# Another table of slots for two sixteen-head attentions in a four-layer gated cross-attention kernel

## The chip, the cores and the metric

The kernel is one program on one core of a Trainium2 chip. The metric is the device time of one execution in microseconds. The core has five engines with queues of their own that meet only through semaphores: TensorE (PE, matmuls and transposes; PEld is its weight load), VectorE (DVE), ScalarE (ACT), GpSimd (POOL) and SyncE (SP), which issues the DMAs.

## The reference

`x` is 16 batches of 112 rows by 256. Four layers follow one another, each a gated cross-attention to a context of 375 rows a batch and then a gated feed-forward:

```
x = x + tanh(g_xattn[l]) * attention_l(layernorm(x), ctx)
x = x + tanh(g_ffn[l])   * ffn_l(layernorm(x))
```

The attentions of layers 0, 1 and 2 have 16 heads of 16 columns:

```
q, k, v = rows @ wq, ctx @ wk, ctx @ wv          (layers 1 and 2 with biases)
dots    = q k^T / 4                              (layer 1: clipped to +-100, then masked)
out     = softmax(dots) v                        (per head), joined, @ wo + bo
```

Layer 3's attention has one head. The feed-forwards are two top-2 mixtures of eight experts, a dense eight-expert network and an FP4 one. The change touches the attentions of layers 0 and 2 alone, those without a clip.

## The kernel before, in words

The program runs in stages: attention, experts, attention, experts, attention, dense experts, one-head attention, FP4 network. `attention` is written once and called for layers 0, 1, 2. All scores are computed twice: once straight (L1279, queries on the partitions, "scores"), of which VectorE takes the maximum of each row (L1155), and once turned (L1294, "turned", keys on the partitions), which comes out with the maximum already subtracted, for the negated maximum is an extra row of the stacked queries. ScalarE takes the exponential of the turned scores (L865), and TensorE weighs the values with them (L1318, "weigh"). The value tile has a column of ones, so that the sum of the weights comes out too.

Work is skewed over batches. Body `i` runs for one batch at a time and holds parts of five: batch `i` has its turned scores (12 groups of 4 heads by a third of the keys), exponentials and 4 weighings; batch `i - 1` has its output: turned (L1216, `turn_weighed`), divided by the sums (L1098 and L1100, `divide`, gives `o`), turned back (L1222, `turn_back`), projected (L1230 and L1232, `project_out`), added to x (L1091) and its statistics taken; batch `i + 1` has its 16 straight scores, its maxima (turned by L1390, copied to `m_row` by ScalarE in L944 and spread over a diagonal by GpSimd in L834), and its values in three parts (L1202, copied in L953); batch `i + 2` has its rows turned (L1245, `rows`, copied to `xnT` in L890), its keys (L1202, high half copied in L905, low half in L1110) and its queries (L1371, copied to `qf` in L919 or L916, which GpSimd splits); batch `i + 3` has its norm (L933) and, in layer 0 alone, its context split in a high half (ScalarE, L871) and a low one (VectorE, L975). Bodies -3 to 4 and 11 to 16 are written out, 5 to 10 run in a loop of two.

The order inside a body comes from a table. Each body walks the slots 0 to 31 on every engine's queue, and an operation is issued on an engine when the walk reaches its slot; `PLANS[False]` (L477) is the table for layers 0 and 2, `PLANS[True]` for layer 1. Slots cost nothing and are not times: only the order in which one engine meets its own operations counts, and what each waits for. Within one slot TensorE's order is rows, keys, turned scores, turn_weighed, turn_back, project_out, queries, maxima, values, scores, weigh; ScalarE's is pv copy, xnT, key copies, exponentials, q copy, context, norm, oT, m_row, value copies; VectorE's is key low half, reduces, divide, update, statistics, context low half.

Names in the table: `turned`/`shift` are the slots of the 12 turned groups and of their exponentials, `scores` of the 16 straight scores and their reduces, `weigh` of the 4 weighings, `keys`, `low`, `k_out` of the keys and their two halves, `rows`, `xnT`, `q`, `q_out` of the query path, `values`, `v_out` of the value parts and their copies, `turn`, `divide`, `back`, `oT`, `out`, `update`, `stats` of the output path, `maxima`, `m_out` of the maxima, `split`, `split_low` of the context, `norm` of the norm, `pv` of the copy of what was weighed.

The waits that matter are few. A score waits for the reduce two before it (two banks), a turned group for the exponential two before it (two banks), weighing `n` for the three exponentials of its group. One bank, `misc`, serves rows, queries, turn_weighed, turn_back, project_out and maxima one after the other. The transposes of `turn_back` wait for `o`, `turn_weighed` for the copies of `pv` and `q`, the queries for `xnT`, and the keys of layer 0 for both halves of the context.

Of the kernel before, what the change touches and what calls it, by code (L numbers as in the profile page):

```python
# [459 lines left out]
class Plan:  # L460


    def __init__(self, turned, shift, scores, weigh, keys, low, rows, q, values, turn, divide, back, out, update, stats,
# [10 lines left out]


PLANS = {
    False: Plan(turned=[0, 2, 4, 6, 8, 10, 12, 14, 16, 18, 20, 22], shift=[0, 2, 4, 6, 8, 10, 12, 14, 16, 18, 20, 22],  # L477
                scores=[0, 0, 2, 4, 6, 8, 8, 11, 12, 14, 16, 17, 18, 18, 20, 22], weigh=[8, 23, 27, 27], keys=[0, 2],
                low=[2, 4], rows=0, q=3, values=[16, 20, 31], turn=7, divide=8, back=12, out=18, update=18,
                stats=[18, 23, 24], maxima=28, pv=2, split=26, split_low=22, norm=25, xnT=0, q_out=3, k_out=[0, 2],  # L480
                v_out=[16, 20, 31], oT=14, m_out=26),
    True: Plan(turned=[0, 2, 4, 6, 8, 10, 12, 14, 16, 18, 20, 22],
               shift=[2, 4, 6, 9, 10, 12, 14, 17, 18, 20, 23, 24],
               scores=[0, 1, 2, 4, 4, 9, 9, 10, 11, 13, 13, 15, 16, 17, 18, 19], weigh=[12, 14, 28, 30], keys=[1, 4],
               low=[0, 4], rows=6, q=7, values=[17, 20, 22], turn=11, divide=12, back=16, out=19, update=22,
               stats=[23, 26, 30], maxima=30, pv=0, split=30, split_low=16, norm=29, xnT=5, q_out=9, k_out=[1, 4],
               v_out=[17, 20, 25], oT=16, m_out=31),
}
ST_SLOTS = HG * KT
OPENING_KEYS = {0: [0], 2: [1]}  # L490
# [2237 lines left out]
```

## Time and profile before

| | us |
|---|---|
| median of 3 timed runs | 1390.16 (1388.1 to 1392.35) |
| profiled execution, its own time | 1392.13 |
| span of it, first to last instruction | 1390.4 |
| TensorE busy (matmuls) | 1325.5, 95% |
| VectorE busy | 1105.7, 80% |
| ScalarE busy | 693.2, 50% |
| GpSimd busy | 414.2, 30% |
| layer 0's attention | 45 to 265 |
| layer 2's attention | 797 to 1050 |

Busy time is the union of an engine's records. A matmul's record begins when it starts and its end is modelled, so records overlap; the distance between starts is what an instruction costs the engine. In the timeline, consecutive instructions of one group are merged in one row.

### The profile page before, as it was taken

Reading aid. Unit: us, or ns where it says so; the run is one execution under the profiler, and the core shown is the slowest. Engines: PE = TensorE matmul, PEld = TensorE weight load, DVE = VectorE, ACT = ScalarE, POOL = GpSimd, SP = SyncE. Lnnn points to the kernel's source line nnn. Section 1 sums busy time; section 2 is a strip of 40 time slices with the busy share of each in tenths; the row PEclk is TensorE's granted clock in tenths of the full one; section 3 lists DMA queues with packets and bytes.
Section 4 is the critical chain, followed back from the end, with each engine's and each line's share of the span. In section 5 each row is a group of like instructions: output and inputs, shape, how many; then the busy total and the mean of one; then the engine's idle time right before and its main releaser. Section 6 shows DMA issues by size and latency. Waiting matters only on the chain. (4 is left out here: it accounts for less than half of the span.)

```text
span 1390.4 us, 37331 instructions
## 1 busy us (share of the span) xinstructions
PE 1325.5 (95%) x12290; PEld 1011.5 (73%) x12290; DVE 1105.7 (80%) x3711; ACT 693.2 (50%) x1639; POOL 414.2 (30%) x580
## 2 busy tenths in 40 slices
PE   6899999999999999999999999999999999998998
PEld 5677888755667777777655578878878888986666
DVE  7788778678889988888778877677664886678997
ACT  3566667544345555555434356676663233442331
POOL 2333336534443444447134432332330000000000
PEclk9999999999999999999999999999999999999999
DMA  5544445331333333334011243333346451660000
GB/s 168 156 121 125 123 140 173 86 118 47 84 104 100 89 90 91 86 92 124 28 57 47 72 115 99 97 92 90 103 137 171 162 174 43 162 144 15 16 15 23
DMA packets 134460, 138.16 MB, mean 99 GB/s; under 512 B 38985, under 2 KB 121676, under 8 KB 134220
## 3 DMA queue, kind: packets, MB, share of 16 engines
q1 hardware_dynamic: 134332, 136.51, 34.5%
q8 instruction: 73, 1.20, 0.4%
q14 instruction: 55, 0.45, 0.1%
HBM read 100.98 MB, written 35.48 MB: 98 GB/s over the span
## 5 line engine op out<-in xcount | busy, mean ns | idle before, releaser
L1155 DVE TENSOR_REDUCE negm<-ps 112x1 f32<-112x375 f32 x512 | 260.2, 542 | 106.2 <-PE ps L1279 104.2
L1279 PE MATMUL ps<-kst,qst 96*112 96x375 f16 x768 | 230.0, 332 | 10.1 <-DMA qst<-q_split 5.1
L865 ACT ACTIVATE p<-ps 125x448 f32<-125x448 f32 x336 | 177.1, 543 | 107.8 <-PE ps L1307 71.7
L834 POOL TENSOR_TENSOR qst<-m_row,diag 16x448 f16<-16x448 f16 x128 | 130.1, 1044 | 281.7 <-ACT m_row L944 276.7
L1294 PE MATMUL ps<-qst,kst 112*125 112x224 f16 (+1 forms) x1152 | 209.0, 263 | 3.9 <-ACT p L865 2.3
L1294 PEld LDWEIGHTS ps<-qst,kst 112*125 112x125 f16 (+1 forms) x1152 | 145.7, 137 | 37.6 <-issue 8.7
L1808 PE MATMUL ps<-fw,xs_e 128*128 128x512 f16 x672 | 158.9, 379 | 0.0
L1139 DVE TENSOR_SCALAR ps<-ps 125x448 f32<-125x448 f32 x192 | 120.1, 629 | 29.5 <-PE ps L1294 29.3
L1151 DVE CUSTOM_DVE_ANT_0 with_mask<-ps,mask_add 112x375 f16<-112x375 f32 x256 | 134.4, 545 | 9.3 <-issue 7.8
L1279 PEld LDWEIGHTS ps<-kst,qst 96*112 96x112 f16 x768 | 96.0, 129 | 36.9 <-DVE negm L1155 12.9
L1202 PE MATMUL ps<-wkv_split,ctxT 128*125 128x256 f16 x864 | 118.9, 274 | 0.2 <-DVE ks L1110 0.2
L1202 PE MATMUL ps<-ctxT,wkv_split 128*128 128x375 f16 (+1 forms) x552 | 104.6, 326 | 8.8 <-DVE ctxT L975 8.2
L1808 PEld LDWEIGHTS ps<-fw,xs_e 128*128 128x128 f16 x672 | 65.6, 98 | 63.9
L834 POOL TENSOR_TENSOR mst<-m_row,mask_diag 32x448 f16<-32x448 f16 x64 | 64.1, 1029 | 156.4 <-ACT m_row L944 140.4
L1202 PEld LDWEIGHTS ps<-wkv_split,ctxT 128*125 128x125 f16 (+1 forms) x864 | 96.5, 136 | 2.5 <-issue 1.4
L865 ACT ACTIVATE p_a<-ps 125x448 f32<-125x448 f32 x144 | 78.1, 544 | 29.2 <-PE ps L1307 19.1
L1318 PE MATMUL ps<-p,v 125*32 125x112 f32 x2688 | 88.0, 264 | 0.0
L1202 PEld LDWEIGHTS ps<-ctxT,wkv_split 128*128 128x128 f16 x552 | 53.2, 98 | 38.6 <-issue 11.6
L1307 PE MATMUL ps<-mst,mask_add 128*125 128x448 f16 x192 | 70.9, 378 | 9.8 <-DVE ps L1139 6.9
L1318 PEld LDWEIGHTS ps<-p,v 125*32 125x32 f32 x2688 | 61.0, 110 | 19.9 <-issue 12.9
L1579 ACT ACTIVATE p<-ps,weight_e 128x256 f32<-128x256 f32 x112 | 46.9, 463 | 55.5 <-DVE weight_e L1788 53.7
L2667 PE MATMUL ps<-wgu,xqT 128*128 128x512 f32 (+3 forms) x224 | 69.7, 464 | 3.0 <-DVE xh L2593 2.1
(264 smaller groups left out, 2608.9 us busy)
## 6 DMA issues: line engine op xcount, KB each, us to landing
k_split<-ks SPq DMA_DIRECT2D x48, 375.0 KB, 3.6
kst<-k_split SPq DMA_DIRECT2D x96, 187.5 KB, 2.9
fw<-in_w SPq DMA_DIRECT2D x16, 1024.0 KB, 7.3
qst<-q_split SPq DMA_DIRECT2D x96, 112.0 KB, 2.4
kst<-k_split SPq DMA_DIRECT2D x96, 93.8 KB, 2.7
stage<-in_ctxT SPq DMA_DIRECT2D x16, 375.0 KB, 4.0
rows<-x SPq DMA_DIRECT2D x48, 112.9 KB, 2.2
q_split<-qs SPq DMA_DIRECT2D x96, 56.0 KB, 2.6
```

Source lines behind the costliest of these rows:

```text
L834: pool.tensor_tensor(m_stack[q][m_rows, 4 * hg:4 * hg + 4, :], g.m_row[q][m_rows, :].rearrange("p (o s) -> p o s", o=1) .to_broadcast([n_m ...
L865: act.activation(p[p_of[hg]][kt], ps[0:KR, BK_ST + n % 2, 0:4 * S], ACT.Exp).then_inc(s_exp, 1)
L1139: dve.tensor_scalar(st, st, -CLIP, CLIP, ALU.max, ALU.min).then_inc(s_clip, 1)
L1151: dve.tensor_tensor_reduce(g.with_mask[h % 2][:, :], scored, g.mask_add[1 - par][0:S, :], 1.0, -3e38, ALU.add, ALU.max, g.maxima[1 - par][ ...
L1155: dve.tensor_reduce(g.negm[1 - par][:, h:h + 1], scored, AX_X, ALU.max, negate=True).then_inc(s_max, 1)
L1202: mm = pe.matmul(out, lhs(l, c), rhs(r, c), start=(k == 0), stop=(k == 3 * KC - 1))
L1279: mm = pe.matmul(ps[0:S, BK_S + h % 2, 0:SK], g.q_stack[q][0:96, h, :], g.k_stack[q][0:96, h // 2, :], start=True, stop=True)
L1294: mm = pe.matmul(bank[:, 2 * r * S:2 * (r + 1) * S], g.k_stack[par][0:rows, pr, kt * KR:(kt + 1) * KR], g.q_stack[par][0:rows, 2 * pr:2 * ...
L1307: pe.matmul(bank, g.mask_add[par][:, kt * KR:(kt + 1) * KR], g.m_stack[par][:, 4 * hg:4 * hg + 4, :], start=False, stop=True, skip_group_c ...
L1318: mm = pe.matmul(pv[32 * j:32 * j + 32, hg * S:(hg + 1) * S], g.v[par][:, kt, 4 * hg + j, :], p[p_of[hg]][kt][:, j * S:(j + 1) * S], start ...
L1808: mm = pe.matmul(out, lhs(l, c), rhs(r, c), start=(k == 0), stop=(k == 3 * KC - 1))
L2667: mm = pe.matmul(gate_up[w][:, first:last], xqT[:, c, :], wgu[:, w, c, first:last], start=(c == 0), stop=(c == KC - 1))
```

## The change

The table `PLANS[False]` gets other slots; `PLANS[True]` keeps its values and is only broken into lines in another way. No code that reads the tables is changed.

```diff
-    False: Plan(turned=[0, 2, 4, 6, 8, 10, 12, 14, 16, 18, 20, 22], shift=[0, 2, 4, 6, 8, 10, 12, 14, 16, 18, 20, 22],
-                scores=[0, 0, 2, 4, 6, 8, 8, 11, 12, 14, 16, 17, 18, 18, 20, 22], weigh=[8, 23, 27, 27], keys=[0, 2],
-                low=[2, 4], rows=0, q=3, values=[16, 20, 31], turn=7, divide=8, back=12, out=18, update=18,
-                stats=[18, 23, 24], maxima=28, pv=2, split=26, split_low=22, norm=25, xnT=0, q_out=3, k_out=[0, 2],
-                v_out=[16, 20, 31], oT=14, m_out=26),
+    False: Plan(turned=[0, 2, 4, 6, 8, 10, 12, 14, 16, 17, 20, 22],
+                shift=[0, 2, 4, 6, 8, 10, 12, 14, 16, 17, 20, 22],
+                scores=[0, 1, 2, 4, 6, 7, 8, 11, 12, 14, 16, 17, 18, 18, 20, 22], weigh=[10, 25, 26, 28],
+                keys=[0, 2], low=[2, 4], rows=0, q=3, values=[15, 20, 31], turn=7, divide=10, back=14, out=18,
+                update=18, stats=[18, 23, 24], maxima=31, pv=2, split=23, split_low=22, norm=24, xnT=1,
+                q_out=3, k_out=[0, 2], v_out=[15, 20, 29], oT=15, m_out=26),
```

## Rows read from the trace of the kernel before

**Rows 1.** Stages: start:end and length, busy us of each engine, PEclk, DMA share, GB/s.
```profile
core 0: us, PE busy (x) PEld busy (x) DVE busy (x) ACT busy (x) POOL busy (x), PEclk, DMA share, GB/s
...
45.00:265.00 220.00, 215.82 (x2722) 176.16 (x2721) 178.94 (x435) 150.04 (x338) 86.78 (x114) 0.99 0.46 133
...
797.00:1050.00 253.00, 246.49 (x3058) 202.30 (x3057) 173.63 (x444) 163.28 (x378) 80.56 (x109) 1.00 0.36 103
```

**Rows 2.** Waits, 820 to 1035 us: who <- for whom: us in total, times, longest.
```profile
PEld ps L1222 <- DVE o L1100: 5.1, 14, 0.4
PEld ps L1216 <- issue: 4.1, 13, 0.4
...
ACT qf L916 <- PE ps L1371: 3.4, 13, 0.3
```

**Rows 3.** Timeline of TensorE, layer 2: start, us, instruction, count, idle before.
```profile
834.12 0.41 PE L1222 MATMUL ps<-ident,o 112*128 112x112 f32 x2 [0.15 <-DVE o L1100]
...
848.57 0.36 PE L1294 MATMUL ps<-qst,kst 112*125 112x224 f16 x2
849.08 0.41 PE L1222 MATMUL ps<-ident,o 112*128 112x112 f32 x2 [0.15 <-DVE o L1100]
...
849.49 0.36 PE L1294 MATMUL ps<-qst,kst 112*125 112x224 f16 x2
849.69 0.32 PE L1279 MATMUL ps<-kst,qst 96*112 96x375 f16 x1
```

**Rows 4.** Timeline of VectorE in the same body.
```profile
848.60 0.42 DVE L1100 TENSOR_TENSOR o<-ps,rsums 112x256 f32<-112x256 f32 x1
```

**Rows 5.** Timeline of TensorE, layer 0.
```profile
197.62 0.59 PE L1279 MATMUL ps<-kst,qst 96*112 96x375 f16 x2
198.15 0.78 PE L1318 MATMUL ps<-p,v 125*32 125x112 f32 x24
...
199.26 0.36 PE L1294 MATMUL ps<-qst,kst 112*125 112x224 f16 x2
199.66 0.41 PE L1222 MATMUL ps<-ident,o 112*128 112x112 f32 x2
```

**Rows 6.** Line L1222 in layer 0: what its engine waited for: us, times.
```profile
  DVE o L1100: 3.5, 14
```

**Rows 7.** Timeline of VectorE, layer 0, the body of rows 5.
```profile
199.18 0.42 DVE L1100 TENSOR_TENSOR o<-ps,rsums 112x256 f32<-112x256 f32 x1
```

**Rows 8.** Timeline of TensorE, layer 1: a weighing between turned group and score.
```profile
533.49 0.78 PE L1318 MATMUL ps<-p,v 125*32 125x112 f32 x24
534.21 0.53 PE L1279 MATMUL ps<-kst,qst 96*112 96x375 f16 x2
```

**Rows 9.** Timeline of ScalarE, layer 2.
```profile
842.11 0.35 ACT L890 ACTIVATE xnT<-ps 128x224 f32<-128x224 f32 x1
...
843.88 0.55 ACT L887 ACTIVATE pv<-ps 128x448 f32<-128x448 f32 x1
```

**Rows 10.** Timeline of TensorE, layer 2, the start of that body.
```profile
841.63 0.36 PE L1245 MATMUL ps<-ident,xn 112*128 112x112 f32 x2
841.83 1.12 PE L1202 MATMUL ps<-ctxT,wkv_split 128*128 128x375 f16 x6
...
844.61 1.04 PE L1371 MATMUL ps<-xnT,wq 128*128 128x112 f32 x8
```

**Rows 11.** Timeline of three engines, layer 0, a body's end and the next's start.
```profile
204.99 0.59 ACT L933 ACTIVATE xn<-x,row_shift,rstd 112x256 f32 x1
...
205.48 0.82 ACT L871 ACTIVATE ctxT<-stage 128x750 f32 x1
...
206.56 0.94 DVE L975 TENSOR_TENSOR ctxT<-stage,ctxT 128x750 f32 x1 [0.60 <-ACT ctxT L871]
...
207.23 0.36 PE L1245 MATMUL ps<-ident,xn 112*128 112x112 f32 x2
...
207.64 1.12 PE L1202 MATMUL ps<-ctxT,wkv_split 128*128 128x375 f16 x6
```

**Rows 12.** Timeline of TensorE, layer 0, body 5: the third score.
```profile
119.00 0.37 PE L1279 MATMUL ps<-kst,qst 96*112 96x375 f16 x1 [0.44 <-DVE negm L1155]
```

More of the change, by code:

```diff
@@ L476 @@
 PLANS = {
-    False: Plan(turned=[0, 2, 4, 6, 8, 10, 12, 14, 16, 18, 20, 22], shift=[0, 2, 4, 6, 8, 10, 12, 14, 16, 18, 20, 22],
-                scores=[0, 0, 2, 4, 6, 8, 8, 11, 12, 14, 16, 17, 18, 18, 20, 22], weigh=[8, 23, 27, 27], keys=[0, 2],
-                low=[2, 4], rows=0, q=3, values=[16, 20, 31], turn=7, divide=8, back=12, out=18, update=18,
-                stats=[18, 23, 24], maxima=28, pv=2, split=26, split_low=22, norm=25, xnT=0, q_out=3, k_out=[0, 2],
-                v_out=[16, 20, 31], oT=14, m_out=26),
+    False: Plan(turned=[0, 2, 4, 6, 8, 10, 12, 14, 16, 17, 20, 22],
[4 more added lines that the diff above has]
+                q_out=3, k_out=[0, 2], v_out=[15, 20, 29], oT=15, m_out=26),
     True: Plan(turned=[0, 2, 4, 6, 8, 10, 12, 14, 16, 18, 20, 22],
                shift=[2, 4, 6, 9, 10, 12, 14, 17, 18, 20, 23, 24],
[L484 to L487, printed above, removed]
+               scores=[0, 1, 2, 4, 4, 9, 9, 10, 11, 13, 13, 15, 16, 17, 18, 19], weigh=[12, 14, 28, 30],
+               keys=[1, 4], low=[0, 4], rows=6, q=7, values=[17, 20, 22], turn=11, divide=12, back=16, out=19,
+               update=22, stats=[23, 26, 30], maxima=30, pv=0, split=30, split_low=16, norm=29, xnT=5, q_out=9,
+               k_out=[1, 4], v_out=[17, 20, 25], oT=16, m_out=31),
 }
```

## The prediction

> **What bounds the kernel now.** The profiled execution took 1392.13 us for a span of 1390.4; the median of the three timed runs is 1390.16, 1.97 under it. I sum against the profiled time and carry the sum over to the median. The first view to read is the table by stage [rows 1]: layer 0's attention lies in 45 to 265 us, layer 2's in 797 to 1050. TensorE is busy 215.82 of 220 us in the first and 246.49 of 253 in the second, VectorE 178.94 and 173.63, ScalarE 150.04 and 163.28. TensorE sets the pace; its clock was granted at 0.99 to 1.00, the 2.4 GHz level. No instruction is added or removed, so only waits can be won. The busy share hides them, because a matmul's record runs on under the next one's: two turned-score matmuls fill 0.36 us of record and the next instruction starts after 0.20. So I read starts: a group takes the start of the next minus its own.
>
> The second view is the table of waits of layer 2's attention [rows 2]. TensorE waited for VectorE's `o` before the turn back (L1222) 5.1 us in 14 bodies, and 4.1 us (`issue`) before turn_weighed (L1216). The third is the timeline: from one turn back to the next, 834.12 to 849.08, a body of layer 2 takes 14.96 us [rows 3].
>
> **The change, part by part.** Slots are only positions in lists, so each engine's order has to be written out before and after. On TensorE weigh 1, 2, 3, maxima, values 2 stand after slot 22 in both: maxima from 28 to 31 and weigh from 23, 27, 27 to 25, 26, 28 move past nothing, nor do the last value copy (31 to 29) and m_out on ScalarE. VectorE's order is the same in every steady body (reduces 5, 6, divide, reduce 7), and so are SP's and GpSimd's; no DMA is moved. These edits bring 0. What does move:
>
> (a) The turn back goes behind turned group 7, from behind group 6. It waits for `o`. In layer 2 turned group 6 starts at 848.57 and the turn back at 849.08, 0.51 us; the same group with no wait behind it takes 0.20 (849.49 to 849.69): TensorE stands 0.31 us [rows 3], until `o` ends at 849.02 [rows 4]. Now score 8 (0.16) and turned group 7 (0.20) go in between, 0.36 us, more than the wait. I replayed the body by its durations, offsets from 841.17, from turn_weighed on: turn_weighed 5.22, score 5 at 5.68, turned 4 5.84, score 6 6.03, turned 5 6.19, weigh 0 6.48, score 7 7.19, turned 6 7.40, score 8 7.59, turned 7 7.75, turn back 7.94, score 9 8.19 to 8.35. Score 5 comes 0.19 earlier, so `o` is ready at 7.66. Before, score 9 ended at 8.68: the gain is 0.33 us a body. I count 14 bodies at 0.31: 4.4 us. Bounds: 0, if a new wait takes it, and 14 x 0.36 = 5.0.
>
> In layer 0 the pair takes 0.40 (199.26 to 199.66) against 0.20: 0.20 us [rows 5]. VectorE's `o` ended 14 waits there too, 3.5 us by that view, which starts its count a little earlier than I do [rows 6]; by the starts they go from 0.15 to 0.29. Here VectorE runs from reduce 5 through `o` (199.18 to 199.60 [rows 7]) to reduce 7 with no pause; by replay reduce 7 ends 0.09 us before score 9 is due. I take 14 x 0.20 = 2.8; bounds 0 and 5.0.
>
> (b) The first group is weighed behind turned 5 and ahead of score 7. Layer 1's attention has this order, and there the score starts 0.72 us after the weighing (533.49, 534.21 [rows 8]), as the turned group does here now. 0 for that. Score 5 ahead of turned 4 lets VectorE have it earlier. Scores 5 and 6 in layer 0 take 0.53 (197.62 to 198.15 [rows 5]), 0.12 more than they do in layer 2; of that 0.06 to 0.08 stays, for score 6 is bound to reduce 4. I take 0.04 x 13 = 0.5; bounds -1.5 and 1.5 (0.12 in each of 13 bodies, lost or won).
>
> (c) Values 0 ahead of turned 8, turned 9 ahead of score 11, and on ScalarE the first value copy ahead of exp 8. The copy delays exp 8 to about 9.8 in offsets; turned 10, which needs that bank, is at 11.0. Turned 9 needs exp 7, done by 9.1, and starts at 9.4 or later. 0, hidden by at least 0.3 us of other TensorE work each; without it up to 0.3 a body, 8 us.
>
> (d) xnT behind exp 0. ScalarE copies it at 842.11 now, while it waits for the first keys; it would come when pv does now, at 843.88, and push pv and the second key copy by 0.11 to 0.24 [rows 9]. It ends by 844.24; the queries (L1371) start at 844.61 [rows 10]. The q copy waits for their product anyway, 3.4 us in 13 bodies or 0.26 each [rows 2], which hides the push. 0; bounds 0 and a loss of 26 x 0.2 = 5 us. If `q` were late, turn_weighed, which waits for its copy, would be late, and behind it the whole queue of TensorE.
>
> (e) Layer 0 only: the context goes ahead of norm on ScalarE. Now norm starts at 204.99 and context at 205.48 (0.82), VectorE idles 0.60 us and makes the low half from 206.56 to 207.50. The keys wait for it: rows at 207.23, keys at 207.64, 0.41 us [rows 11], where layer 2, without a context, has 0.20 (841.63 to 841.83 [rows 10]). Seven of 13 bodies have that wait, 1.7 us in all; with the low half 0.5 us earlier it goes. Norm would end at 206.4, and the rows need it at 207.2. In two bodies (3 and 5) steps of rstd follow the context on VectorE without a pause and score 2 stands 0.44 us longer [rows 12]; there 0.5 passes through, 1.0 in both, less 0.4 that (a) has counted in them: 0.6. Bounds of (e): 0 and 3.0.
>
> (f) Bodies 15 and 16, where plain matmuls fill TensorE's waits: 0 to 0.3 a layer; 0.2 in all.
>
> **A rule weighed.** The wait comes at the same place in every body, and a late `o` ends it [rows 2, 4]. The Trainium skill, Perfetto Trace Analysis, Optimization Strategy, says that consistent bubbles on the engine that should be saturated can mean too little SBUF or PSUM for the next tile. By that rule a new order brings nothing here and the time stays at 1390. The trace doesn't agree: the transposes read `o` itself, so another bank would not let them start.
>
> **The sum.** 4.4 + 2.8 (a), 0.5 (b), 1.7 + 0.6 (e), 0.2 (f), the rest 0: 10.2 us. The profiled execution would come to 1381.9, the median to 1390.16 - 10.2 = 1380.0. Late next are, in layer 2, the q copy before turn_weighed, which nobody touches, and in layer 0 score 6 behind reduce 4.
>
> **The rivals.**
> R1, the wait moves. Around divide VectorE works in one run in layer 0 [rows 7]; TensorE, no longer held at the turn back, stops at score 7, 8 or 9, each of which waits for the reduce two before it. For: that run has no gap. Against: by replay reduce 7 is just in time. It takes (a) and (b) of layer 0, 3.3, and leaves 6.9: 1383.3; up to 1385 if (c) or (d) costs a little.
> R2, order is mere order. Each wait on TensorE's one queue comes back as another in both layers, or it is one for buffers as the rule has it. Only (e) stays, or nothing: 1388 to 1390. For: VectorE and ScalarE have dense stretches in each body. Against: both are under 82% busy.
> R3, slower: xnT behind exp 0 hangs the queries on one chain, GpSimd's first product, turned 0, exp 0. Layer 2's turn_weighed waits for the q copy already (4.1 us [rows 2]), so a lateness above 0.26 passes to TensorE in full, and from 0.6 (that and the 0.33 won) the body loses. With the copy 1.0 us late it costs 0.74 x 26 = 19 against 10 won: 1399. Against: xnT ends 0.37 before it is read [rows 9, 10].
>
> **How the numbers follow.** The forecast, a gain of 8 to 12.5 us, has 0.62; R1, 4.2 to 8 us, 0.21; R2 0.13; R3 0.04. A measurement here tells 0.3%, 4.2 us, from none. Faster is the forecast and R1, 0.83; same 0.13; slower 0.04. The range goes down to a gain of 3.2, 1387, which takes in R1, and up to 13.2, where (a) and (e) near their upper bounds, 1377. Outside lie most of R2, R3 and a little below: 0.2.
>
> **What would show it.** In layer 2 the body falls from 14.96 to 14.64, the turn back starts 0.20 behind its turned group, and `o` ends no wait of TensorE. In layer 0 the body is 0.4 to 0.5 shorter, rows to keys is 0.20 in all, and the context's low half starts 0.5 us earlier against the maxima's turn. The 4.1 us before turn_weighed stay. It is wrong if they grow (R3), if scores 7 to 9 wait for VectorE (R1), or if the body keeps its length though the turn back no longer waits (R2).

## The result, and the profile after

The changed kernel takes 1385.88 us (median of 8 runs, 1382.76 to 1389.04) where the kernel before took 1391.06 beside it (8 runs, 1387.6 to 1394.68): ratio 0.9962, 95% interval 0.9949 to 0.9976. A second time it came to 0.9966 (0.9949 to 0.9983). It is faster, by 5.2 us (3.3 to 7.1) and not by the 10.2 forecast; 1385.88 lies inside the range of 1377 to 1387, and half of what was forecast is missing.

The span of the profiled execution is 1381.6 us, 8.8 less than before. Not all of that is the change's, so a ledger is needed. It is made from the starts of three TensorE instructions in each body: maxima (L1390 before, L1391 after), turn_weighed (L1216, L1217) and project_out (L1230, L1231). Summed over bodies 1 to 14 of each layer, us:

```
                         layer 0              layer 2
                       before    after      before    after
maxima to turn_weighed  77.06    75.89       76.69    76.81
turn_weighed to output  70.36    68.77       67.92    64.64
output to maxima        65.08    65.07       64.64    64.64
```

2.76 us in layer 0 and 3.16 in layer 2, together 5.9, which agrees with the timed 5.2 (3.3 to 7.1). Another 1.6 us of the 8.8 lie in body 0 of layer 0 (19.78 us in the profile before, 18.19 after), which waits for its first stacks' DMAs; in the other twelve profiles it took from 17.1 to 19.9, so this is the scatter of executions. 0.6 us lie in layer 1 and 0.2 in body 0 of layer 2.

The stage rows [rows 1] hardly move in busy share, which is why they can't tell this story (same columns):

```profile
45.00:265.00 220.00, 215.63 (x2742) 178.26 (x2740) 179.17 (x434) 149.22 (x344) 89.15 (x119) 1.00 0.48 135
...
797.00:1050.00 253.00, 248.15 (x3067) 206.73 (x3068) 175.83 (x462) 161.55 (x381) 79.47 (x106) 1.00 0.36 104
```

The table of waits of layer 2 after (815 to 1030 us) has no row for the turn back any more, where [rows 2] had 5.1 us; scores that wait for VectorE's reduce have become the first of TensorE's waits (4.4 us in 18 times, where the same view before has 2.1 us in 4), and the wait before turn_weighed is the 4.1 us it was:

```profile
PEld ps L1280 <- DVE negm L1156: 4.4, 18, 0.7
PEld ps L1217 <- issue: 4.1, 13, 0.4
```

The timeline of TensorE in a written-out body of layer 2 after, from score 8 on, answers to [rows 3]:

```profile
843.57 0.32 PE L1280 MATMUL ps<-kst,qst 96*112 96x375 f16 x1
843.73 0.36 PE L1295 MATMUL ps<-qst,kst 112*125 112x224 f16 x2
843.93 0.35 PE L1223 MATMUL ps<-ident,o 112*128 112x112 f32 x2
844.18 0.37 PE L1280 MATMUL ps<-kst,qst 96*112 96x375 f16 x1
844.39 0.82 PE L1203 MATMUL ps<-wkv_split,ctxT 128*125 128x256 f16 x6
```

The turn back starts 0.20 us behind turned group 7 (843.73 to 843.93), as forecast. But score 9 comes 0.25 us behind it and the values 0.21 behind that. VectorE in the same body answers to [rows 4]:

```profile
843.22 0.42 DVE L1101 TENSOR_TENSOR o<-ps,rsums 112x256 f32<-112x256 f32 x1
843.58 1.00 DVE L1156 TENSOR_REDUCE negm<-ps 112x1 f32<-112x375 f32 x2
```

The second row is two reduces in one, and reduce 7 is the first of them; it starts at 843.58, takes 0.55 and ends at 844.13, and score 9, which needs its bank, starts at 844.18. `o` is in time, reduce 7 isn't quite. In a loop body the same place costs more, 0.30 us from score 9 to the values, and these take 0.70 instead of 0.66; the last row is the weight load of those values, which starts after 0.17 us in which it waited for nothing that the profile shows:

```profile
918.23 0.35 PE L1223 MATMUL ps<-ident,o 112*128 112x112 f32 x2
918.49 0.37 PE L1280 MATMUL ps<-kst,qst 96*112 96x375 f16 x1
918.79 0.86 PE L1203 MATMUL ps<-wkv_split,ctxT 128*125 128x256 f16 x6
919.49 0.36 PE L1295 MATMUL ps<-qst,kst 112*125 112x224 f16 x2
```

```profile
918.78 0.52 PEld L1203 LDWEIGHTS ps<-wkv_split,ctxT 128*125 x5 [0.17 <-issue]
```

In layer 0 the context now comes ahead of norm, and VectorE begins the low half earlier (timelines of ScalarE, VectorE and TensorE, answering to [rows 11]):

```profile
186.54 0.82 ACT L872 ACTIVATE ctxT<-stage 128x750 f32 x1
187.26 0.59 ACT L934 ACTIVATE xn<-x,row_shift,rstd 112x256 f32 x1
```

```profile
187.62 0.94 DVE L976 TENSOR_TENSOR ctxT<-stage,ctxT 128x750 f32 x1
```

```profile
188.77 0.36 PE L1246 MATMUL ps<-ident,xn 112*128 112x112 f32 x2
189.02 0.65 PE L1203 MATMUL ps<-ctxT,wkv_split 128*128 x3
```

The low half ends at 188.56, before the rows are even turned; rows to keys is 0.25 where it was 0.52 in the same body (body 10).

### The profile page after: what moved, and what is told of

The parts are those of the page before. It is cut to its first block and busy times, and to the rows that moved or that the text cites. A ratio compares the mean times of both kernels' runs of the same rounds, so it can differ in the third digit from the quotient of the medians.

```text
span 1381.6 us, 37331 instructions
## 1 busy us (share of the span) xinstructions
PE 1323.2 (96%) x12290; PEld 1013.7 (73%) x12290; DVE 1106.8 (80%) x3711; ACT 686.2 (50%) x1639; POOL 412.5 (30%) x580
## 5 line engine op out<-in xcount | busy, mean ns | idle before, releaser
L1280 PE MATMUL ps<-kst,qst 96*112 96x375 f16 x768 | 240.3, 335 | 10.7 <-DVE negm L1156 5.6
L835 POOL TENSOR_TENSOR qst<-m_row,diag 16x448 f16<-16x448 f16 x128 | 128.3, 1030 | 274.4 <-ACT m_row L945 269.6
L1295 PEld LDWEIGHTS ps<-qst,kst 112*125 112x125 f16 (+1 forms) x1152 | 149.5, 137 | 29.7 <-ACT p L866 3.6
L1203 PE MATMUL ps<-wkv_split,ctxT 128*125 128x256 f16 x864 | 118.5, 273 | 0.0
L1203 PE MATMUL ps<-ctxT,wkv_split 128*128 128x375 f16 (+1 forms) x552 | 105.7, 329 | 7.0 <-DVE ctxT L976 7.0
L1203 PEld LDWEIGHTS ps<-wkv_split,ctxT 128*125 128x125 f16 (+1 forms) x864 | 96.6, 136 | 3.5 <-issue 3.1
L866 ACT ACTIVATE p_a<-ps 125x448 f32<-125x448 f32 x144 | 74.7, 541 | 42.3 <-PE ps L1295 22.6
L1203 PEld LDWEIGHTS ps<-ctxT,wkv_split 128*128 128x128 f16 x552 | 53.9, 99 | 36.8 <-issue 9.7
L954 ACT ACTIVATE v<-ps 125x256 f32<-125x256 f32 x144 | 55.3, 384 | 39.9 <-PE ps L1203 35.4
```

What stands on the lines that cost most here:

```text
L835: pool.tensor_tensor(m_stack[q][m_rows, 4 * hg:4 * hg + 4, :], g.m_row[q][m_rows, :].rearrange("p (o s) -> p o s", o=1) .to_broadcast([n_m ...
L866: act.activation(p[p_of[hg]][kt], ps[0:KR, BK_ST + n % 2, 0:4 * S], ACT.Exp).then_inc(s_exp, 1)
L1203: mm = pe.matmul(out, lhs(l, c), rhs(r, c), start=(k == 0), stop=(k == 3 * KC - 1))
L1280: mm = pe.matmul(ps[0:S, BK_S + h % 2, 0:SK], g.q_stack[q][0:96, h, :], g.k_stack[q][0:96, h // 2, :], start=True, stop=True)
L1295: mm = pe.matmul(bank[:, 2 * r * S:2 * (r + 1) * S], g.k_stack[par][0:rows, pr, kt * KR:(kt + 1) * KR], g.q_stack[par][0:rows, 2 * pr:2 * ...
```

## The experiments

Twelve runs were made, of ten new kernels: one of them ran twice (x4, u1), and the changed kernel ran again (z1). Eight of the kernels were timed in a single execution, and whole runs scatter by 3 us either way. In the traces a written-out body that waits for no DMA repeats to 0.01 us from one execution to the next, a loop body to 0.05, so most verdicts rest on "the stretch": turn_weighed to project_out in layer 2, in written-out bodies and in loop bodies. Before it is 4.83 and 4.83 to 5.06, after 4.56 and 4.70.

**A shorter reduce 7** (x1). Head 7's maximum is taken over a third of its keys.

```diff
+                                scored = ps[0:S, BK_S + h % 2, 0:SK // 3] if h == 7 else scored
```

> The changed kernel, with the reduce of score 7 in layers 0 and 2 over 125 instead of 375 columns (so the maximum of head 7 is that of a third of its keys). Theory T1: in the changed kernel the wait that was ahead of the turn back now stands at score 9, which waits for reduce 7, the last of VectorE's run (reduce 5, 6, divide, reduce 7). With that reduce about 0.26 us shorter, the stretch from turn_weighed to project_out falls from 4.56 to 4.45 us in layer 2's written-out bodies and from 4.70 to about 4.45 in its loop bodies, and layer 0's by about 0.1 too; the score behind the turn back takes 0.16 instead of 0.20 or 0.30. Rival T2: the two waits in front of the values cost it, because they now come two groups behind the turn back; then all stays at 4.56 and 4.70.

The stretch is 4.45 in written-out and loop bodies of layer 2 alike, and 4.58 (after: 4.69) and 4.56 (4.80) in layer 0. TensorE and VectorE in layer 2:

```profile
845.75 0.35 PE L1224 MATMUL ps<-ident,o 112*128 112x112 f32 x2
845.94 0.32 PE L1281 MATMUL ps<-kst,qst 96*112 96x375 f16 x1
846.10 0.71 PE L1204 MATMUL ps<-wkv_split,ctxT 128*125 128x256 f16 x5
```

```profile
845.40 0.90 DVE L1157 TENSOR_REDUCE negm<-ps 112x1 f32<-112x125 f32 x2
```

0.19 and 0.16 instead of 0.25 and 0.21: T1 stands, T2 falls. Two things hung on that one late reduce: 0.06 us of waiting, and 0.04 more for score 9 itself, whose weight load starts only with the wait's end. The rows of PEld show it: after the change score 9's weights load from 844.18, when score 9 starts; in x1 they load from 845.84, 0.10 ahead of it.

```profile
844.18 0.13 PEld L1280 LDWEIGHTS ps<-kst,qst 96*112 96x112 f16 x1
```

```profile
845.84 0.13 PEld L1281 LDWEIGHTS ps<-kst,qst 96*112 96x112 f16 x1
```

In the loop bodies another 0.14 went with it.

**The turn back alone** (x2), on the kernel before.

```diff
-                low=[2, 4], rows=0, q=3, values=[16, 20, 31], turn=7, divide=8, back=12, out=18, update=18,
+                low=[2, 4], rows=0, q=3, values=[16, 20, 31], turn=7, divide=8, back=14, out=18, update=18,
```

> The kernel before, with only the turn back moved from slot 12 to slot 14 (behind turned group 7); all else as before. T1 (ring of two score banks behind VectorE's run): score 9 waits for reduce 7 here too, by more, since score 7 and score 9 are nearer: turn_weighed to project_out in layer 2 falls from 4.83 only to about 4.73 (the changed kernel: 4.56), so the first weighing behind turned group 5 and the earlier score 5 carry half of the gain. Rival T2 (the values' waits are what eats the gain): the values are far behind here, the turn back's 0.31 us come out in full, 4.52.

The stretch is 4.78 in layer 2's written-out bodies; in layer 0's it is 4.91 where before had 4.88, and 4.91 where before had 4.80 (bodies 11 to 13). Over 14 bodies the edit on which the forecast put 7.2 us brings 0.5 us in layer 2 and costs 0.3 in layer 0. The size was near my expectation (4.73), my reason wasn't: score 9 starts 0.19 us behind the turn back (862.84 to 863.03) as it does with no wait (x1), but turned group 7 comes 0.44 behind score 8 instead of 0.16. This is x2:

```profile
862.16 0.32 PE L1279 MATMUL ps<-kst,qst 96*112 96x375 f16 x1
862.60 0.41 PE L1294 MATMUL ps<-qst,kst 112*125 112x224 f16 x2
862.84 0.35 PE L1222 MATMUL ps<-ident,o 112*128 112x112 f32 x2
863.03 0.32 PE L1279 MATMUL ps<-kst,qst 96*112 96x375 f16 x1
```

What it waits for, the next kernel's rows show too.

**The turn back and score 5** (y1), on the kernel before.

```diff
-                scores=[0, 0, 2, 4, 6, 8, 8, 11, 12, 14, 16, 17, 18, 18, 20, 22], weigh=[8, 23, 27, 27], keys=[0, 2],
+                scores=[0, 0, 2, 4, 6, 7, 8, 11, 12, 14, 16, 17, 18, 18, 20, 22], weigh=[8, 23, 27, 27], keys=[0, 2],
```

> The kernel before, with the turn back at slot 14 and score 5 at slot 7 (ahead of turned group 4), nothing else. Theory T1 as refined after the turn back alone gave 0.05 us: VectorE's run reduce 5, 6, divide, reduce 7 sets when score 9 can go, and only an earlier score 5 starts that run earlier. Then this pair alone gives nearly the whole gain of layer 2: turn_weighed to project_out 4.58 us in written-out bodies (before 4.83, turn back alone 4.78, the change 4.56). Rival: it is the weighing behind turned group 5 that lets the turn back pay; then this stays at 4.75 or above.

4.78, a miss: the rival's number. With the turn back moved, the earlier score 5 brings nothing. The timelines of TensorE and ScalarE show a third party:

```profile
868.31 0.32 PE L1279 MATMUL ps<-kst,qst 96*112 96x375 f16 x1
868.75 0.41 PE L1294 MATMUL ps<-qst,kst 112*125 112x224 f16 x2
868.99 0.35 PE L1222 MATMUL ps<-ident,o 112*128 112x112 f32 x2
```

```profile
868.15 0.55 ACT L865 ACTIVATE p<-ps 125x448 f32<-125x448 f32 x1 [0.67 <-PE ps L1294]
```

Turned group 7 (868.75) needs the bank that exp 5 empties at 868.70. With no turn back ahead of it, it stands 0.28 us for ScalarE. Exp 5 is late because turned group 5 comes only behind the first weighing. Before the change the wait for `o` at the turn back lay on top of this one and hid it. The table of waits of x2 (820 to 1035 us) has it in every body:

```profile
PEld ps L1294 <- ACT p L865: 5.7, 14, 0.4
```

**The turn back and the weighing** (y2), on the kernel before: `back=14` and `weigh=[10, 23, 27, 27]`.

> The kernel before, with the turn back at slot 14 and the first weighing at slot 10 (behind turned group 5), nothing else. Refined T1: the run on VectorE starts as late as before, so turn_weighed to project_out stays at 4.75 to 4.80 us in layer 2 (4.78 with the turn back alone). Rival: 4.60 or less.

4.72 in written-out bodies, just below T1's range and far from the rival's. The wait for exp 5 is gone and reduce 7 is what is late, 0.42 us from the turn back to score 9 instead of 0.25:

```profile
860.67 0.38 PE L1222 MATMUL ps<-ident,o 112*128 112x112 f32 x2
861.09 0.37 PE L1279 MATMUL ps<-kst,qst 96*112 96x375 f16 x1
```

```profile
860.50 0.99 DVE L1155 TENSOR_REDUCE negm<-ps 112x1 f32<-112x375 f32 x2
```

**Score 5 alone** (y3), on the kernel before: `scores` as in y1, `back=12` as before.

> The kernel before, with score 5 at slot 7 alone; the turn back stays behind turned group 6. Refined T1: divide's output comes 0.19 us earlier and the wait at the turn back shrinks by as much, 0.31 to 0.12: turn_weighed to project_out 4.64 to 4.66 us in layer 2; in layer 0 it stays within 0.05 of 4.88, because score 5 there waits for reduce 3 anyway. Rival: without moving the turn back nothing is won, 4.83.

4.67 in layer 2's written-out bodies, as T1 said to 0.01; in loop bodies 4.78 and more. In layer 0 bodies 2 and 4 go from 4.88 to 4.80, more than the 0.05 that T1 allowed; bodies 11 and 13 had 4.80 before and keep it. So score 5 alone brings 0.16 in layer 2, more than the turn back and the weighing together (0.11).

The effects don't add up, though 0.16 + 0.11 happens to be the 0.27 of the whole change. Score 5 brings 0.16 with the turn back in its old place, 0.00 once that is moved (x2 to y1), and 0.13 once the weighing is moved as well (y2's 4.72 to y4's 4.59, below; y4 also has the rest of the change except the values' move). The rest of the 0.27 is y4's 0.03, for the values. No run has score 5 and the weighing without the turn back, so whether the turn back had to move at all stays open.

**The values behind turned group 8 again** (y4), on the changed kernel: `values=[16, 20, 31]`, `v_out=[16, 20, 29]`.

> The changed kernel with the first values and their copy back at slot 16 (values behind turned group 8, two instructions further behind score 9, which waits for reduce 7). T3: behind a real wait TensorE's sequencer has no lead over the array, and the values' register work shows; with a turned group in between it catches up. Layer 2's loop bodies fall from 4.70 to 4.60 or less, the written-out ones from 4.56 to about 4.52. Rival: the register work costs the same wherever it stands, 4.70 stays.

4.59 in written-out bodies, 4.77 to 5.06 in loop bodies: all worse. The loop bodies did not catch up at all, against T3 as I had put it. Turned group 8, now right behind score 9, meets exp 6, whose bank it needs. In written-out bodies that costs 0.03. In layer 2's loop bodies ScalarE starts exp 6 late, 2.65 to 2.94 us behind turn_weighed where written-out bodies have 2.57, and in three of them, bodies 6, 8 and 10, turned group 8 stands up to 0.42 us for it (y4, body 6, ScalarE and the weight load):

```profile
905.33 0.98 ACT L866 ACTIVATE p_a<-ps 125x448 f32<-125x448 f32 x2 [0.94 <-PE ps L1295]
```

```profile
905.92 0.19 PEld L1295 LDWEIGHTS ps<-qst,kst 112*125 112x125 f16 x2 [0.42 <-ACT p_a L866]
```

Exp 6 is as late in the changed kernel (2.65 to 2.93), but there the values stand in between and cover it. This place of the values, for which the forecast had 0, is therefore worth 1.0 us over the 14 bodies of layer 2 (207.13 against 206.09) and 0.6 in layer 0 (body 12, which waits for a DMA in y4, left out): some 1.7 of the 5.9 us.

**The context alone** (x3), on the kernel before: `split=23`.

> The kernel before, with only the context's conversion ahead of norm on ScalarE (slot 26 to 23). If the two gains are independent: maxima to turn_weighed in layer 0 falls from 77.06 us over 14 bodies to about 75.9, turn_weighed to project_out stays at 70.36 there and layer 2 stays at 209.25 in all. Rival: VectorE gets to the low half no sooner without the rest of the change, and nothing moves. Bodies 3 and 5 keep their wait of 0.7 and 0.6 us at the third score in both theories, because VectorE had no idle time before the low half in bodies 2 and 4.

Maxima to turn_weighed in layer 0 is 75.83 (77.06 before, 75.89 after): the context's move is independent of the rest and is worth 1.2 us. Layer 2 stays at 209.22. Turn_weighed to project_out in layer 0 is 72.32 instead of 70.36, all of it in body 12 (6.83 us instead of 4.80), which waits for a DMA. Bodies 3 and 5 keep 6.06 and 6.08. The row in which I could have seen this stood in the trace before; VectorE reaches the low half of body 2 with no idle time in front:

```profile
82.27 0.54 DVE L1155 TENSOR_REDUCE negm<-ps 112x1 f32<-112x375 f32 x1
82.73 0.93 DVE L975 TENSOR_TENSOR ctxT<-stage,ctxT 128x750 f16<-128x750 f32 x1
```

**xnT first again** (z3), on the changed kernel: `xnT=0`.

> The changed kernel with xnT back at slot 0, ahead of exp 0. All theories: maxima to turn_weighed stays within 0.3 us of 75.9 in layer 0 and 76.8 in layer 2 over 14 bodies, the move of xnT neither costs nor brings. If it cost, these fall by 0.1 us a body.

75.98 and 76.69 (after: 75.89 and 76.81; the changed kernel a second time 75.91 and 76.77). Nothing, as forecast in (d); R3 had no ground.

**Bodies 5 to 10 written out** (x4, and again u1), on the changed kernel.

```diff
-        pairs = (B - 10) // 2
+        pairs = 0
...
-        step.loop(pairs, per_trip, two)
```

> The changed kernel with bodies 5 to 10 of the three sixteen-head attentions written out instead of looped (same order of work, waits on constants). Theory T3: TensorE's sequencer works out register values for waits and addresses in the loop, and behind a real wait it has no lead, so each loop body loses 0.3 us: written out, bodies 5 to 10 take 14.64 in layer 0 and 14.69 in layer 2 and 18.71 in layer 1, together some 3.7 to 4.5 us less than the changed kernel, ratio to before 0.993. Rival: the loop's extra is data or DMA waits at that point of the stage, or fetching the longer program costs as much; then the bodies keep 14.9 to 15.1, ratio 0.996 or higher.

> The changed kernel with bodies 5 to 10 of the three attentions written out, once more and with more rounds, since it is the best so far. By its trace it has 3.3 us less than the changed kernel over bodies 1 to 14 of layers 0 and 2 and some 0.7 less in layer 1. If that holds, its ratio to before lies at 0.993 to 0.995, against 0.996 to 0.997 of the changed kernel. Rival: the first ratio (0.9943) was a lucky one, and it comes out at 0.996.

The ratio to before is 0.9943 (0.9922 to 0.9965), and again 0.9937 (0.9919 to 0.9955), 1383.92 us against 1390.99. The stretch is 4.56 in all bodies of layer 2; bodies 6 to 10 of layer 0 take 14.63 (body 5, with its wait at the third score, 15.39), those of layer 2 14.69, those of layer 1 18.71. Sums over bodies 1 to 14 (u1): 208.08 and 204.29, 3.4 us less than the changed kernel, and 0.6 in layer 1's bodies 1 to 13. This version beats the kernel before in both measurements. The changed kernel it beats by the trace surely, by the times probably: 0.9937 lies under the changed kernel's interval of 0.9949 to 0.9976, and the intervals overlap a little. The changed kernel has register instructions on TensorE's sequencer for the addresses of keys and values (a row of the view of line L1203):

```profile
L1203 PEldq FUSED_REGOPS  x288: 46/46/60, 113.6 to 969.7; - x144
```

and the written-out one has none on that line. Its table of waits in layer 2 has no wait before the values either, where the changed kernel has this one (815 to 1030 us):

```profile
PEld ps L1203 <- issue: 1.2, 7, 0.2
```

That writing the bodies out wins the time back is shown; that it is the register instructions, and not something else of the loop, is argued from these rows and from nothing more. At the same place of a body that was a loop body (body 7), the values start 0.20 behind score 9 instead of 0.30 and are done 0.66 later. Exp 6 starts at 2.57 in every body of layer 2, so ScalarE's lateness went with the loop too:

```profile
916.18 0.37 PE L1279 MATMUL ps<-kst,qst 96*112 96x375 f16 x1
916.38 0.82 PE L1202 MATMUL ps<-wkv_split,ctxT 128*125 128x256 f16 x6
917.04 0.36 PE L1294 MATMUL ps<-qst,kst 112*125 112x224 f16 x2
```

**The changed kernel again** (z1), and **written out with score 7 ahead of the first weighing** (z2: as x4, and `weigh=[11, 25, 26, 28]`).

> The changed kernel, unaltered, beside the written-out one on the same chip. The trace showed 5.9 us less over bodies 1 to 14 of the two attentions; ratio to before 0.996, so some 1385 where before has 1390. It is here for the ratio of the next kernel to it, and for how much body 0 of layer 0 and body 12 (waits for a DMA) differ between executions of the same kernel.

> The changed kernel with bodies 5 to 10 of the three attentions written out and score 7 ahead of the first weighing. T1: in layer 0 VectorE is free before score 7 arrives (reduce 7 starts 0.46 us after divide's output does, 0.36 would do), so reduce 7 and score 9 come 0.1 us earlier: turn_weighed to project_out 4.59 instead of 4.69; in layer 2 reduce 7 already starts as soon as VectorE is free, 4.55 stays. Time some 1.1 us under the written-out kernel, ratio to before 0.993. Rival: score 7 itself waits for reduce 5 now that no weighing stands between, and both stay or grow.

z1 took 1384.92, ratio 0.9966. z2 is worse than its base: stretch 4.75 in layer 2 (4.56) and 4.78 in layer 0 (4.69), 1386.86 us, ratio 0.9973 (0.9957 to 0.9988). The rival held:

```profile
857.34 0.36 PE L1294 MATMUL ps<-qst,kst 112*125 112x224 f16 x2
857.78 0.37 PE L1279 MATMUL ps<-kst,qst 96*112 96x375 f16 x1
858.08 0.78 PE L1318 MATMUL ps<-p,v 125*32 125x112 f32 x24
```

Score 7 comes 0.44 us behind turned group 5 instead of 0.20, because it meets reduce 5, and the weighing that used to cover this stands behind it. The wait at score 9 is gone (it comes 0.20 behind the turn back), as T1 said of it, but its price was paid earlier.

## Why the prediction was wrong

**What bounds the kernel** was right: the gain lies in TensorE's waits and in the two stretches named, and nothing else moved. The range held, but the sum did not: 10.2 us were forecast and 5.9 are in the ledger. 1.1 of the missing 4.3 are in (a) of layer 2 (3.28 of 4.4), 1.7 in (a) and (b) of layer 0 (1.59 of 3.3), 1.1 in (e) (1.17 of 2.3); (f) had 0.2, and the stretch from the last maxima to the last project_out, which it priced, is 15.29 in layer 0 before and after and 14.15 and 14.19 in layer 2. Maxima to turn_weighed in layer 2, put at 0, rose by 0.1.

**(a), the turn back, failed.** "Now score 8 (0.16) and turned group 7 (0.20) go in between, 0.36 us, more than the wait" counts what stands in front of the turn back and not what stands behind it, and it makes the whole wait a gain in all 28 bodies. 7.2 us were forecast for (a) and 0.5 for (b); turn_weighed to project_out fell by 3.28 us in layer 2 and 1.59 in layer 0, 4.9 in all, and with (c)'s values back in their place (y4) it falls by 2.1 and 0.9, body 12 left out in layer 0. Three things were late at nearly the same time there, `o`, exp 5 and reduce 7, and the wait for `o` was only the one in front: 0.31 us long, with one of 0.28 for exp 5 right behind it. x2, y1, y2, y3 and y4 take the 0.27 of a written-out body of layer 2 apart, in this order: 0.05 for the turn back alone, 0.06 more when the weighing lets exp 5 come sooner, 0.13 more when score 5 starts VectorE's run sooner, 0.03 for the values.

In layer 2's written-out bodies the replay was off by 0.05 only (4.50 replayed, 4.56 measured), and that is in part luck. It gave score 9 a start 0.25 behind the turn back, a distance read from a turn back that had waited; without any wait it is 0.19 (x1), and the other 0.06 turned out to be the wait for reduce 7. I had used 0.16 us for every score and checked only layer 0's score 9 against its reduce; in layer 2 score 9 starts 0.06 late for reduce 7, and a wait that short also costs the hidden weight load, 0.04.

**The loop was not in the replay at all.** Six of 14 bodies in each layer run in it. There the same order has 4.70 instead of 4.56 in layer 2, and 4.80 to 4.83 instead of 4.69 in layer 0. This is the larger part of what is missing in layer 2: its six loop bodies won 1.1 us where 6 x 0.31 = 1.9 were counted, the other eight 2.2 where 2.5 were. Without the values' move the loop bodies would have won 0.2 (y4). The trace before showed that they differ, had I compared bodies (in layer 2 15.04 to 15.27 in the loop, 14.95 to 14.97 outside).

**Layer 0's term was mis-sized.** I took 0.20 in 14 bodies. Bodies 1 and 3 gained nothing (5.77 and 6.12 before and after), for VectorE, which has five extra statistics in each and runs without a pause, bounds them. Bodies 2 to 13 elsewhere won 0.07 to 0.19, body 14 0.25. R1, the wait moves to the next score behind VectorE's run, had 0.21 and is what happened, in both layers and not in one; the time, too, lies in its stretch of 4.2 to 8 us. It had no wait for exp 5, though.

**(b)** was nearly 0: turned group 6 starts in layer 0 0.2 us earlier in all 14 bodies together, where 0.5 were counted. Score 5 no longer waits a long time for reduce 3, but turned group 4, score 6 and the group behind it make up for it. **(c)** was put at 0 for the wrong reason: I asked only what the copy would delay and not what the values would cover. It brought 0.03 in a written-out body and 0.07 to 0.36 in a loop body of layer 2, 1.7 us in all (y4). **(d)** was 0 (z3), hidden as said. R3 called the 4.1 us before turn_weighed a wait for the q copy; the row says `issue`, a wait for nothing that the profile shows, and it stayed at 4.1.

**(e)** was half right. Rows to keys was to give 1.7 us and gave 1.2: the waits for the context went whole (x3), and 0.06 to 0.14 us stay in the loop bodies, which are gone when these are written out (rows to keys is then 0.19 to 0.20 in every body, and maxima to turn_weighed 74.95 instead of 75.89). The 0.6 us of bodies 3 and 5 were wrong: the half microsecond by which the low half comes earlier is VectorE's idle time in [rows 11], and I carried it over to two bodies in which VectorE had none.

**The rule weighed**, too little PSUM behind a consistent bubble (the Trainium skill, Perfetto Trace Analysis, Optimization Strategy), I set aside because the transposes read `o`. For the wait that was there this holds. But the waits that took its place are both waits for one of two banks, score 9 for reduce 7's and turned group 7 for exp 5's; the first stands in every written-out body of the changed kernel and of y2, the second in every body of x2 and y1. No run here tried a third bank, so whether one would help stays open.

## What to carry to other kernels

Before you price the removal of a wait, write down for the next five instructions behind it when each one's own producer is done. A visible wait hides every later one that is shorter, and what can be won is the distance to the second, not the length of the first (here 0.05 of 0.31). Replay all kinds of bodies, the looped ones too, and look for idle time in the very body in which you mean to use it; and when several small reorderings come together, test each alone and in pairs, since here the turn back, which looked decisive, brought 0.05 us a body, score 5 brought 0.16 or nothing according to what else had moved, and the values, put at 0, brought over a quarter of the gain.

## What the runs showed of the hardware that was not expected

- A loop body cost 0.1 to 0.5 us more than the same body written out (layer 2: 14.90 to 15.15 against 14.69; layer 1: 18.81 against 18.71). On TensorE 0.14 of it showed right behind a real wait: without reduce 7's wait the loop bodies' stretch fell to 4.45, that of the written-out ones, with no code removed (x1). On ScalarE exp 6 started 0.08 to 0.36 us later in layer 2's loop bodies than in written-out ones. Both were gone when the bodies were written out (u1).
- A TensorE wait of 0.06 us cost 0.10: score 9, which had it, took 0.20 instead of 0.16 to the next start, in every written-out body, since its weight load was no longer hidden (x1's rows).
- In body 12 of layer 0 the stacks of the next batch can come late: it took 14.6 to 14.9 us in eight of fourteen executions, 15.1 to 15.7 in four, 16.77 in x3's and 18.44 in x1's; in those six a score waited for its queries' DMA. The first load of the experts' weights is issued at the start of body 11 (206.76 in the trace before); that it is what delays the stacks was not tested. The row of x1's waits in 217 to 230 us:

```profile
PEld ps L1281 <- DMA qst<-q_split: 2.3, 1, 2.3
```

Body 12, like body 0, adds to the scatter of 3 us between executions of one kernel. Whether shorter bodies, which leave such DMAs less time, make it worse was not tested.
